# A dense chunk's constant row and sum in the tick's second third, and scatters that wait tile by tile

## Chip, cores and metric

The kernel runs on one core of a Trainium2 chip. The metric is the device time of one execution in microseconds, the median of three runs.

## What is computed

Two graph layers work on x, 100000 nodes by 64 features, over 25000 edges sorted by destination (destinations are 100000 u^2 for uniform u, so they lie densest at low nodes). The reference, cut down:

```
h = relu(layernorm(x))
hs = h * rsqrt(out_deg + 1);  agg = (segment_sum(hs[src] * mask, dst) + hs) * rsqrt(in_deg + 1)
h1 = leaky_relu(agg @ W1 + b1);  the same once more with W2, b2;  x = x + result
h = relu(layernorm(x));  w = ssp(ssp(edge_64 @ W1' ...) ...) * edge_128
s = segment_sum(h[src] * w, dst) / max(count, 1);  x = x + ssp(ssp(s @ W3 + b3) @ W4 + b4)
```

Here ssp(v) is softplus(v) - log 2. A node that no edge reaches depends on its own row alone in both layers. That is the "dense" work, done for all nodes; rows of nodes that edges reach are computed apart and written over the dense result at the end.

## The kernel before

**Dense work.** The nodes are cut into 98 chunks of 1024 (NBLK), a chunk being a tile of 128 partitions by 8 nodes by 64 features. Each chunk goes through a pipeline of ticks; tick c has three thirds, and the engines' functions `dense` (TensorE L1310, ScalarE L1647, SyncE L1837, VectorE L2076) walk through them. In tick c TensorE does in the first third the transpose of chunk c (L1243, into bank e0; only where TensorE centres), the first weight's product of chunk c-2 (`dense_w1`, L1292 and the bias rows L1295, bank d2) and the constant row of chunk c-4 (`dense_rest`, L1307, added to bank d3); in the second third it centres chunk c (`dense_cen`, L1281, bank d1) and transposes the scaled chunk c-1 (L1243); in the last third it forms the second weight's product of c-3 (`dense_w2`, L1266 and bias L1268, bank d3). For chunks 11 to 63 centring is done by VectorE instead (L2056 to L2058).

ScalarE: first third Ln and Exp for the variance of c-1 (L1630, L1631), the relu of c-4 (L1645, reads d3), the copy of the transposed chunk, the relu of c-2 (L1640, reads d2); second third the square of c (L1625) and the copy of c-1 (L1607). VectorE: first third four small steps and the scaled chunk of c-1 (`dense_hs`, L2047), then h2 of c-4 (`dense_h2`, L2068, reads d3), then h1 of c-2 (`dense_h1`, L2063); second third the variance of c (L2034); last third the output sum of c-4 (`dense_o`, L2074). The constant row waits for the relu of the same chunk, h2 for the constant row, and `dense_w2` of chunk c waits until h2 of chunk c-1 has read bank d3.

SyncE, in the first third: it stores the output of c-5 (L1831), fetches x of c+3 (L1826), and then confirms chunk c-7 (L1834 and L1835): it waits until that store has landed and raises s_stored by one.

**Edge work.** The 196 tiles of 128 edges (T), plus two columns for the rows' ends (T2 = 198), are grouped in 25 octets of 8 tiles (NO). After two opening phases come stages: B (radial network and histogram), A (first product at the edges), C (gathered second layer), D (messages and the last two products). The dense thirds are spread by count over points between the edge steps, 31 in B, 6 between A and C, 72 in C over 92 points (23 octets, four points each), 6 between C and D, and 75 in D over 112 points (28 steps, four points each); the last 116 thirds (ticks 63 to 101) follow alone, as point E. In the code of each engine a step's order is written out by hand. In D on TensorE: L1527, L1254, L1391, L1254, L1380, point 0, the W4 product, point 1, the W3 product, point 2, the transpose of the next gathered rows, point 3. On VectorE: the variance of the edges, cy (L2334), the message, point 0, the result (L2348, L2352), point 1, s1 (L2342), points 2 and 3. In C on TensorE: the transpose of cy, point 0, L1483 and L1380, point 1, the weight's product, points 2 and 3; on VectorE: points 0 and 1, cy (L2278, L2281), point 2, cx (L2289, L2294), point 3.

**Scatter.** GpSimd first gathers rows (L2385, L2394), one indirect DMA for each tile, and last scatters the 198 tiles of results over the dense output (L2456). Before an octet it waits for its result and until s_stored has reached `chunks_due` of that octet, a number that VectorE works out in the first phase (`step_due`, L853 to L859) from the last destination in the octet; the last octet waits for all 98 chunks. The number is loaded by L2452, the wait is L2453.

Of the kernel before, what the change touches and what calls it, by code (L numbers as in the profile page):

```python
# [4 lines left out]
ALU = mybir.AluOpType  # L5
# [25 lines left out]
def gnn_kernel(nc, x, src, dst, radial, edge_h, gW1, gb1, gW2, gb2,  # L31
# [66 lines left out]
    with ExitStack() as ctx:  # L98
# [31 lines left out]
        rc_slot = sb("rc_slot", [P, T2])  # L130
        root_rows = sb("root_rows", [P, 2, P])
        out_scale2 = sb("out_scale2", [P, NC])
        chunks_due = sb("chunks_due", [1, NO], I32)
        unsorted = sb("unsorted", [1, 1], I32)


# [157 lines left out]
        with ExitStack() as ph:  # L294
# [51 lines left out]
            lo_f = sb("lo_f", [P, 2, T])  # L346
            hi_f = sb("hi_f", [P, 2, T])
            row_f = sb("row_f", [P, 2, T])
            due_f = sb("due_f", [1, NO], I32)
            dst_last = sb("dst_last", [P, T + 1])  # L350
            prev_col = sb("prev_col", [P, 2])
            carr = sb("carr", [P, 2, P])
# [45 lines left out]
            with nc.Block() as block:  # L398
# [358 lines left out]
                def _(dve):  # L757
# [94 lines left out]

                    def step_due():  # L853

                        link(dve.tensor_copy(due_f[:, 0:NO - 1],
                                             dst_last[0:1, 1:(NO - 1) * J + 1].rearrange("o (n j) -> o n j", j=J)[:, :, J - 1]))
                        link(dve.tensor_scalar(due_f[:, 0:NO - 1], due_f[:, 0:NO - 1], 10, None, ALU.logical_shift_right))
                        dve.memset(chunks_due[:, NO - 1:NO], NBLK)
                        dve.tensor_scalar(chunks_due[:, 0:NO - 1], due_f[:, 0:NO - 1], 1, NBLK, ALU.add, ALU.min)  # L859

                    def step_total():

# [175 lines left out]
        HIST_LAST = NO + 2  # L1038
        VS, VG, VX, VOUT = 3, 5, 8, 3
        LEAD = VX - 5  # L1040
        CONFIRM = 2
        A_LAST, C_LAST, D_LAST = NO + 2, NO + 1, NO + 3
        points = ([("B", k, i) for k in range(HIST_LAST) for i in range(2)] + [("AC", 0, 0)]
                  + [("C", k, i) for k in range(NO - 2) for i in range(4)] + [("CD", 0, 0)]
# [18 lines left out]
        with ExitStack() as ph:  # L1063
# [170 lines left out]
            with nc.Block() as block:  # L1234
                @block.tensor
                def _(pe):
# [73 lines left out]
                    def dense(point):  # L1310
                        for m in parts[point]:
                            c = m // 3
                            if m % 3 == 0:
                                if c < NBLK and c not in by_rows:
                                    dense_t1(c)
                                if 0 <= c - 2 < NBLK:
                                    dense_w1(c - 2)
                                if 0 <= c - 4 < NBLK:
                                    dense_rest(c - 4)
                            elif m % 3 == 1:  # L1320
                                if c < NBLK and c not in by_rows:
                                    dense_cen(c)
                                if 0 <= c - 1 < NBLK:
                                    dense_t2(c - 1)
                            elif 0 <= c - 3 < NBLK:
                                dense_w2(c - 3)
# [495 lines left out]
                def _(sp):  # L1822
# [14 lines left out]
                    def dense(point):  # L1837
                        for m in parts[point]:
                            c = m // 3
                            if m % 3 == 0:  # L1840
                                if 0 <= c - 5 < NBLK:
                                    store_out(c - 5)
                                if c + LEAD < NBLK:
                                    fetch_x(c + LEAD)
                                if 0 <= c - 5 - CONFIRM < NBLK:
                                    confirm(c - 5 - CONFIRM)

                    def edges(to, v, signal, o):
                        if o == NO - 1:
# [156 lines left out]
                        dense(("D", k, 3))  # L2006
                    dense(("E", 0, 0))
                    for c in range(TICKS - 5, NBLK):
                        store_out(c)
                    for c in range(TICKS - 5 - CONFIRM, NBLK):  # L2010
                        confirm(c)
                    sp.wait_ge(s_sc, 16 * T2)

# [1 line left out]
                def _(dve):  # L2015
# [60 lines left out]
                    def dense(point):  # L2076
                        for m in parts[point]:
                            c = m // 3
                            if m % 3 == 0:
                                if 0 <= c - 1 < NBLK:  # L2080
                                    dense_hs(c - 1)
                                if 0 <= c - 4 < NBLK:
                                    dense_h2(c - 4)
                                if 0 <= c - 2 < NBLK:
                                    dense_h1(c - 2)
                                if c in by_rows:
                                    dense_centre(c)
                            elif m % 3 == 1:
                                if c < NBLK:
                                    dense_var(c)  # L2090
                            elif 0 <= c - 4 < NBLK:
                                dense_o(c - 4)
# [282 lines left out]
                def _(pool):  # L2375
# [73 lines left out]

                    for o in range(NO):  # L2450
                        pool.wait_ge(S["res"], o + 1)
                        pool.wait_ge(s_stored, pool.value_load(chunks_due[:, o:o + 1], min_val=1, max_val=NBLK))  # L2452
                        pool.sem_inc(s_turn, 1)  # L2453
                        for t in range(nt2(o)):
                            n = o * J + t
                            pool.indirect_dma_start(  # L2456
                                out, bass.IndirectOffsetOnAxis(ap=out_u[:, n:n + 1], axis=0),
                                res[:, n, :], None,
                                bounds_check=last_node, oob_is_err=False).then_inc(s_sc, 16)
# [27 lines left out]
```

## Time and profile before

| what | value |
|---|---|
| median of 3 runs | 1792.34 us (1788.96 to 1795.77) |
| profiled execution, its own time | 1791.1 us |
| its span | 1789.5 us |
| busy: TensorE matmul | 1373.3 us (77%) |
| busy: VectorE | 1242.0 us (69%) |
| busy: GpSimd | 1251.0 us (70%) |
| busy: ScalarE | 821.1 us (46%) |

The span runs from the first to the last instruction of the profiled execution; its own time holds also what lies around it. PE is TensorE's matmul, PEld its weight load, DVE VectorE, ACT ScalarE, POOL GpSimd, SP SyncE. A busy share is a mean over stages that have different limits.

### The profile page before, as it was taken

Reading aid. Unit: us, or ns where it says so; the run is one execution under the profiler, and the core shown is the slowest. Engines: PE = TensorE matmul, PEld = TensorE weight load, DVE = VectorE, ACT = ScalarE, POOL = GpSimd, SP = SyncE. Lnnn points to the kernel's source line nnn. Section 1 sums busy time; section 2 is a strip of 40 time slices with the busy share of each in tenths; the row PEclk is TensorE's granted clock in tenths of the full one; section 3 lists DMA queues with packets and bytes.
Section 4 is the critical chain, followed back from the end, with each engine's and each line's share of the span. In section 5 each row is a group of like instructions: output and inputs, shape, how many; then the busy total and the mean of one; then the engine's idle time right before and its main releaser. Section 6 shows DMA issues by size and latency. Waiting matters only on the chain.

```text
span 1789.5 us, 27428 instructions
## 1 busy us (share of the span) xinstructions
PE 1373.3 (77%) x8615; PEld 1056.0 (59%) x8615; DVE 1242.0 (69%) x2998; ACT 821.1 (46%) x1906; POOL 1251.0 (70%) x1211
## 2 busy tenths in 40 slices
PE   3799885567556688888877678967887887779993
PEld 1466553335434467767666556746777776657772
DVE  6999873138678866666667567856675676688883
ACT  0233324465455444444333233424565565566662
POOL 5888777477777777777077777547777567776733
PEclk9899997678788799999888889979898899899997
DMA  1232233687677467777576557854453544233431
GB/s 47 52 69 56 69 71 71 193 240 218 183 203 213 122 150 178 180 177 167 135 202 175 163 164 195 221 146 112 135 144 101 129 136 116 64 109 130 138 110 47
DMA packets 446072, 247.49 MB, mean 138 GB/s; under 512 B 363261, under 2 KB 391228, under 8 KB 445780
## 3 DMA queue, kind: packets, MB, share of 16 engines
q1 hardware_dynamic: 408168, 214.47, 43.6%
q0 software_dynamic: 37760, 31.26, 7.6%
q8 instruction: 71, 1.16, 0.3%
q14 instruction: 73, 0.60, 0.1%
HBM read 155.46 MB, written 91.69 MB: 138 GB/s over the span
## 4 chain that ended last, share of the span: by engine, by line
PE 37%; POOL 18%; issue 11%; ACT 7%; DVE 7%; DMA 1%; POOLq 0%; ACTq 0%; DVEq 0%; SPq 0%
POOL p_cio L2385 11%; POOL p_xs L2394 6%; PE bank_e L1391 5%; PE bank_fl L1380 4%; PE bank_e L1266 4%; PE bank_e L1243 3%; PE bank_d L1266 3%; PE bank_d L1281 2%; PE bank_d L1292 2%; PE bank_e L1527 2%; PE bank_e L1483 2%; PE bank_d L1254 2%; PE bank_e L1444 1%; PE bank_e L1416 1%; PE bank_e L1429 1%
## 5 line engine op out<-in xcount | busy, mean ns | idle before, releaser
L2394 POOL DMA_INDIRECT p_xs<-table_x,p_code_x x196 | 205.4, 1048 | 109.8 <-issue 57.6
L522 POOL DMA_INDIRECT p_own<-in_x_dram,p_dst_u x198 | 237.1, 1198 | 64.3 <-issue 60.0
L2456 POOL DMA_INDIRECT out_dram<-p_res,out_u x198 | 204.2, 1031 | 110.1 <-issue 62.8
L2394 POOL DMA_INDIRECT p_xs<-table_h,p_code_c x196 | 204.2, 1042 | 99.1 <-issue 59.4
L2385 POOL DMA_INDIRECT p_cio<-table_c,row_u x196 | 197.4, 1007 | 80.6 <-issue 59.4
L2394 POOL DMA_INDIRECT p_xs<-in_x_dram,src_u x196 | 197.7, 1009 | 59.7 <-issue 59.7
L620 PE MATMUL bank<-p_hot_hi,p_hot_lo 128*128 128x392 f16 x784 | 150.7, 341 | 21.0 <-DVE p_hot_hi L965 20.5
L620 PEld LDWEIGHTS bank<-p_hot_hi,p_hot_lo 128*128 128x128 f16 x784 | 76.0, 100 | 89.1 <-DVE p_hot_hi L965 35.0
L1266 PE MATMUL bank_d<-gW,p_h1T 128*128 128x128 f32 x784 | 112.9, 291 | 2.7 <-DVE p_h L2068 2.6
L1266 PEld LDWEIGHTS bank_d<-gW,p_h1T 128*128 128x128 f32 x784 | 106.7, 207 | 4.8 <-issue 4.0
L1292 PE MATMUL bank_d<-p_hsT,gW 128*128 128x512 f32 x196 | 103.9, 612 | 4.0 <-ACT p_hsT L1607 4.0
L1391 PE MATMUL bank_e<-p_y,p_seg 128*128 128x64 f32 (+1 forms) x784 | 101.5, 287 | 0.0
L1391 PEld LDWEIGHTS bank_e<-p_y,p_seg 128*128 128x128 f32 x784 | 100.8, 208 | 0.0
L1607 ACT ACTIVATE p_res<-bank_e 128x512 f32<-128x512 f32 (+1 forms) x75 | 44.2, 589 | 107.6 <-PE bank_e L1335 99.2
L2034 DVE TENSOR_REDUCE p_var<-p_sq 128x8 f32<-128x512 f32 x98 | 67.0, 683 | 36.5 <-ACT p_sq L1625 35.6
L2068 DVE SCALAR_TENSOR_TENSOR p_h<-bank_d,p_rel 128x512 f32<-128x512 f32 x98 | 67.3, 687 | 33.9 <-PE bank_d L1307 31.4
L1640 ACT ACTIVATE p_rel<-bank_d 128x512 f32<-128x512 f32 x98 | 58.2, 594 | 53.4 <-PE bank_d L1295 53.4
L1380 PE MATMUL bank_fl<-p_seg,p_y 128*128 128x100 f32 x392 | 77.4, 352 | 0.0
L1243 PE MATMUL bank_e<-ident,p_hs 128*128 128x128 f32 x392 | 66.6, 297 | 13.4 <-DVE p_hs L2047 8.2
L1307 PE MATMUL bank_d<-bias,ones 65*128 65x512 bf16 x98 | 39.8, 406 | 47.2 <-ACT p_rel L1645 47.2
L1625 ACT ACTIVATE p_sq<-p_xT 128x512 f32<-128x512 f32 x53 | 33.2, 627 | 80.0 <-DVE p_xT L2058 79.9
L1483 PE MATMUL bank_e<-p_xs,p_seg 128*128 128x128 f32 (+1 forms) x392 | 59.0, 316 | 12.1 <-DMA p_xs<-table_h,p_code_c 12.1
(379 smaller groups left out, 3680.6 us busy)
## 6 DMA issues: line engine op xcount, KB each, us to landing
p_seg<-seg_d SPq DMA_DIRECT2D x72, 512.0 KB, 5.3
p_xin<-in_x_dram SPq DMA_DIRECT2D x97, 256.0 KB, 3.1
out_dram<-p_ot SPq DMA_DIRECT2D x97, 256.0 KB
p_res<-in_edge_attr_dram SPq DMA_DIRECT2D x24, 512.0 KB
p_res<-dst_rows SPq DMA_DIRECT2D x24, 512.0 KB, 6.4
seg_d<-p_seg SPq DMA_DIRECT2D x24, 512.0 KB, 7.0
table_h<-p_res SPq DMA_DIRECT2D x48, 256.0 KB, 3.8
table_x<-p_res SPq DMA_DIRECT2D x48, 256.0 KB, 3.9
```

What stands on the lines that cost most here:

```text
L522: pool.indirect_dma_start(own[:, o % VO, t * D:(t + 1) * D], None, x, bass.IndirectOffsetOnAxis(ap=dst_u[:, n:n + 1], axis=0), bounds_chec ...
L620: last = pe.matmul(bank[b][:, 0:HC], hot_lo[:, n % GROUP, b // 2, (b % 2) * P:(b % 2 + 1) * P], hot_hi[:, n % GROUP, b // 2, :], start=Fal ...
L1243: last = pe.transpose(e0[:, q * P:(q + 1) * P], rows[:, q * P:(q + 1) * P], ident[:])
L1266: pe.matmul(to[:, q * P:(q + 1) * P], rows[:, q * P:(q + 1) * P], w[:], start=(q == 0), stop=False, skip_group_check=True)
L1292: pe.matmul(d2[:], gW1_2[:], hsT[:], start=True, stop=False, skip_group_check=True)
L1380: last = pe.matmul(fl[:, at:at + 4 * (REPEAT // 2)].rearrange("p (r t k) -> p r t k", t=2, k=2), rows(q), seg[:, g % VS, 2 * q:2 * q + 2, ...
L1391: last = pe.matmul(e3[:, t * D:to], seg[:, g % VS, t, :], y[:, o % 2, t // 2, at:at + to - t * D], start=(t == 0), stop=False, skip_group_ ...
L1483: last = pe.matmul(e3[:, t * D:to], seg[:, (2 * NO + o) % VS, t, :], xs[:, g % VG, t * D:to], start=True, stop=True)
L2068: dve.scalar_tensor_tensor(h2[:], d3[:], SLOPE, rel2[:], ALU.mult, ALU.add).then_inc(S["h2"], 1)
L2385: pool.indirect_dma_start(cio[:, n, :], None, table_c, bass.IndirectOffsetOnAxis(ap=row_u[:, n:n + 1], axis=0), bounds_check=last_c, oob_i ...
L2394: pool.indirect_dma_start(xs[:, g % VG, t * D:(t + 1) * D], None, table, bass.IndirectOffsetOnAxis(ap=rows[:, n:n + 1], axis=0), bounds_ch ...
L2456: pool.indirect_dma_start(out, bass.IndirectOffsetOnAxis(ap=out_u[:, n:n + 1], axis=0), res[:, n, :], None, bounds_check=last_node, oob_is ...
```

## The change

The constant row moves on TensorE, and h2 on VectorE, from the first to the second third. SyncE confirms chunk c-6 instead of c-7, ahead of the tick's store and fetch. GpSimd waits tile by tile in the last two octets, by a due number for each tile.

```diff
-        chunks_due = sb("chunks_due", [1, NO], I32)
+        chunks_due = sb("chunks_due", [1, T2], I32)
...
-            due_f = sb("due_f", [1, NO], I32)
+            due_f = sb("due_f", [1, T - 1], I32)
...
-                        link(dve.tensor_copy(due_f[:, 0:NO - 1],
-                                             dst_last[0:1, 1:(NO - 1) * J + 1].rearrange("o (n j) -> o n j", j=J)[:, :, J - 1]))
-                        link(dve.tensor_scalar(due_f[:, 0:NO - 1], due_f[:, 0:NO - 1], 10, None, ALU.logical_shift_right))
-                        dve.memset(chunks_due[:, NO - 1:NO], NBLK)
-                        dve.tensor_scalar(chunks_due[:, 0:NO - 1], due_f[:, 0:NO - 1], 1, NBLK, ALU.add, ALU.min)
+                        link(dve.tensor_copy(due_f[:], dst_last[0:1, 1:T]))
+                        link(dve.tensor_scalar(due_f[:], due_f[:], 10, None, ALU.logical_shift_right))
+                        dve.memset(chunks_due[:, T - 1:T2], NBLK)
+                        dve.tensor_scalar(chunks_due[:, 0:T - 1], due_f[:], 1, NBLK, ALU.add, ALU.min)
...
-        CONFIRM = 2
+        CONFIRM = 1
...
                                 if 0 <= c - 2 < NBLK:
                                     dense_w1(c - 2)
+                            elif m % 3 == 1:
                                 if 0 <= c - 4 < NBLK:
                                     dense_rest(c - 4)
-                            elif m % 3 == 1:
                                 if c < NBLK and c not in by_rows:
                                     dense_cen(c)
...
                             if m % 3 == 0:
+                                if 0 <= c - 5 - CONFIRM < NBLK:
+                                    confirm(c - 5 - CONFIRM)
                                 if 0 <= c - 5 < NBLK:
                                     store_out(c - 5)
                                 if c + LEAD < NBLK:
                                     fetch_x(c + LEAD)
-                                if 0 <= c - 5 - CONFIRM < NBLK:
-                                    confirm(c - 5 - CONFIRM)
...
                     for c in range(TICKS - 5, NBLK):
+                        confirm(c - CONFIRM)
                         store_out(c)
-                    for c in range(TICKS - 5 - CONFIRM, NBLK):
+                    for c in range(NBLK - CONFIRM, NBLK):
                         confirm(c)
...
                                 if 0 <= c - 1 < NBLK:
                                     dense_hs(c - 1)
-                                if 0 <= c - 4 < NBLK:
-                                    dense_h2(c - 4)
                                 if 0 <= c - 2 < NBLK:
                                     dense_h1(c - 2)
                                 if c in by_rows:
                                     dense_centre(c)
                             elif m % 3 == 1:
+                                if 0 <= c - 4 < NBLK:
+                                    dense_h2(c - 4)
                                 if c < NBLK:
                                     dense_var(c)
...
-                        pool.wait_ge(s_stored, pool.value_load(chunks_due[:, o:o + 1], min_val=1, max_val=NBLK))
-                        pool.sem_inc(s_turn, 1)
                         for t in range(nt2(o)):
                             n = o * J + t
+                            if o >= NO - 2 or t == 0:
+                                due = n if o >= NO - 2 else n + J - 1
+                                pool.wait_ge(s_stored, pool.value_load(chunks_due[:, due:due + 1], min_val=1, max_val=NBLK))
+                                pool.sem_inc(s_turn, 1)
                             pool.indirect_dma_start(
```

## Rows read from the trace of the kernel before

**Rows 1.** Stages: window, busy us of PE, PEld, DVE, ACT, POOL, granted clock, DMA.

```profile
894.00:1212.00 318.00, 243.06 (x1517) 200.58 (x1515) 219.28 (x452) 105.69 (x226) 223.89 (x215) 0.88 0.66 181
1212.00:1592.00 380.00, 301.51 (x1982) 262.61 (x1983) 256.45 (x539) 219.53 (x441) 277.46 (x266) 0.89 0.42 114
1592.00:1790.00 198.00, 165.57 (x1131) 119.89 (x1129) 141.44 (x321) 111.93 (x245) 108.46 (x106) 0.93 0.34 109
```

**Rows 2.** The output's tile from 1596 to 1753: ns min/median/max, first and last start.

```profile
L2074 DVE TENSOR_TENSOR p_ot<-p_h,p_xin x34: 680/680/682, 1596.6 to 1752.8; 128x512 f32<-128x512 f32 x34
```

**Rows 3.** Timeline of one tick of the tail: start, duration, engine, line [idle before].

```profile
1605.03 1.06 PE L1266 MATMUL bank_d<-gW,p_h1T 128*128 128x128 f32 x8
...
1607.54 0.39 PE L1295 MATMUL bank_d<-ioT,b_diag 64*128 64x128 bf16 x4
...
1607.97 0.60 ACT L1640 ACTIVATE p_rel<-bank_d 128x512 f32<-128x512 f32 x1 [0.31 <-PE bank_d L1295]
...
1608.29 0.69 DVE L2068 SCALAR_TENSOR_TENSOR p_h<-bank_d,p_rel 128x512 f32<-128x512 f32 x1
...
1608.90 0.68 DVE L2063 SCALAR_TENSOR_TENSOR p_h1T<-bank_d,p_rel 128x512 f32<-128x512 f32 x1
...
1609.76 1.06 PE L1266 MATMUL bank_d<-gW,p_h1T 128*128 128x128 f32 x8
```

**Rows 4.** Timeline of the end, and behind it two pieces of the chain.

```profile
1755.69 1.13 PE L1266 MATMUL bank_d<-gW,p_h1T 128*128 128x128 f32 x8
...
1758.58 0.69 DVE L2068 SCALAR_TENSOR_TENSOR p_h<-bank_d,p_rel 128x512 f32<-128x512 f32 x1 [1.84 <-PE bank_d L1307]
...
1759.42 1.13 PE L1266 MATMUL bank_d<-gW,p_h1T 128*128 128x128 f32 x8 [0.88 <-DVE p_h L2068]
...
1764.52 0.98 POOL L2456 DMA_INDIRECT out_dram<-p_res,out_u  x1 [22.73 <-SPq L1835]
...
1766.12 0.69 DVE L2074 TENSOR_TENSOR p_ot<-p_h,p_xin 128x512 f32<-128x512 f32 x1
...
1781.25 0.98 POOL L2456 DMA_INDIRECT out_dram<-p_res,out_u  x1 [0.30 <-issue]
...
1766.84 2.02 DMA out_dram<-p_ot
...
1769.67 0.98 POOL out_dram L2456
```

**Rows 5.** Loads of the due numbers by tile, and a VectorE conversion of 196 elements.

```profile
L2452 POOLq TENSOR_LOAD <-chunks_due x25: 283/288/585, 1462.6 to 1767.6; - x25
...
42.08 0.26 DVE L846 CAST out_u<-p_next_f 128x196 uint32<-128x196 f32 x1
```

**Rows 6.** Waits: us in total, times, longest; message stage, then gather stage.

```profile
PE bank_d L1307 <- ACT p_rel L1645: 34.9, 19, 2.6
...
DVE p_h L2068 <- PE bank_d L1307: 21.2, 8, 4.3
```

**Rows 7.** Timeline of two steps of the message stage.

```profile
1519.82 0.39 PE L1307 MATMUL bank_d<-bias,ones 65*128 65x512 bf16 x1 [1.83 <-ACT p_rel L1645]
...
1521.36 0.60 ACT L1674 ACTIVATE p_pa<-bank_e 128x512 f32<-128x512 f32 x1 [1.11 <-PE bank_e L1268]
...
1490.53 0.69 DVE L2342 SCALAR_TENSOR_TENSOR p_s<-bank_e,p_pa 128x512 f32<-128x512 f32 x1 [0.17 <-ACT p_pa L1676]
...
1492.05 1.16 PE L1527 MATMUL bank_e<-center,p_axT 128*128 128x128 f32 x8 [2.39 <-ACT p_axT L1614]
```

**Rows 8.** Timeline of the gather stage, one octet, and GpSimd's wait behind the gathers.

```profile
1093.88 1.06 PE L1266 MATMUL bank_d<-gW,p_h1T 128*128 128x128 f32 x8
...
1095.97 0.69 DVE L2281 TENSOR_TENSOR p_cy<-p_cy,ii_slot 128x512 f32<-128x512 f32 x1
...
1096.72 0.66 PE L1243 MATMUL bank_e<-ident,p_cy 128*128 128x128 f32 x4 [1.57 <-DVE p_cy L2281]
...
1181.59 0.99 POOL L2394 DMA_INDIRECT p_xs<-table_x,p_code_x  x1 [28.91 <-DMA table_x<-p_res]
```

## The prediction

> **What bounds the kernel now.** I read the stages first [rows 1]. The gather stage (894 to 1212 us) and the message stage (1212 to 1592) mix dense work into steps for edges; from 1592 on only dense chunks and scatters are left. TensorE (PE) is busiest in all three, with 243 of 318, 302 of 380 and 166 of 198 us, and full in none: the time is set by loops that run from engine to engine.
>
> The dense tail is regular. From 1596.6 to 1752.8 us 34 output sums follow one another [rows 2], so a chunk takes (1752.8 - 1596.6)/33 = 4.73 us. The loop behind that runs through one PSUM bank: centring, ScalarE's square, DVE's variance, two small ScalarE functions, four small DVE ones, the scaled chunk, centring again. In that order PE is given the second weight's product (L1266 into bank_d) at 1605.03 and at 1609.76 [rows 3], and waits for nothing before it: DVE's sum h2 (L2068) ended at 1608.29 + 0.69 = 1608.98.
>
> The end is another chain. GpSimd's first scatter of octet 23 starts at 1764.52 after 22.73 us idle, released by SyncE's confirmation that chunk 94 is stored; 14 scatters follow at (1781.25 - 1764.52)/13 = 1.287 us [rows 4]. The last dense sum starts at 1766.12, so its store lands (1766.84 + 2.02 = 1768.86) while scatters are still queued. What bounds the end is thus the late start of octet 23, not the last chunk.
>
> **Scatter waits tile by tile, and confirmation one tick earlier.** By the destinations drawn, the 128-edge tiles 184 to 193 are due after 88, 89, and so on to 97 stored chunks, tiles 194 and 195 and the two columns of row ends (196, 197) after all 98. So octet 23 (tiles 184 to 191, now due at 95 as a whole) gives GpSimd about one tile a tick, no backlog stands at the end, and after the last confirmation four scatters remain. Last dense sum ends at 1766.12 + 0.69 = 1766.81. Store to landing is 2.02; from landing to a scatter's start I take 1769.67 - 1768.87 = 0.80 [rows 4]. Then three pitches: the last scatter starts 0.03 + 2.02 + 0.80 + 3 x 1.287 = 6.7 us after the dense end, where it is 1781.25 - 1766.81 = 14.4 now. That is **-7.7 us**. What lies behind the last scatter (to 1789.5) stays.
> Its costs: 13 more loads of a due number, 0.288 us each [rows 5]. The last of the 25 begins at 1767.6, over 7 us before octet 24's first scatter (six scatters before 1781.25 inclusive: 1774.8), so the queue reads ahead and a load lies beside a scatter. After a stall it can't: 0 to 3 x 0.29 = 0.9 us, I take 0. The due numbers themselves (three DVE steps, 195 elements for 24) lengthen the first phase: a conversion of 196 elements takes 0.26 [rows 5], so at most 0.8 and at least nothing is added, I take half; **+0.4**. SyncE now waits for a store of one tick ago ahead of the next store and fetch; a landing of 2.02 is inside a tick of 4.73, and ticks are longer elsewhere, so 0. Queued behind it are the store, the fetch three chunks ahead and all edge loads; it would cost only with landings over a tick.
> The Trainium skill ("DMA: Bandwidth & Descriptors", Anatomy of one DMA) warns that the receipt of a write can take surprisingly long, above all to HBM. The sum by a doubled receipt would be 2 us worse; the one landing shown here is 2.02, and I keep it.
>
> **The move in the dense tail.** There PE's own order stays as it is (L1292, L1295, constant row L1307, centring follow each other in either version), but DVE's becomes h1, h2 instead of h2, h1. The second weight's product of chunk c-3 overwrites the bank that h2 of c-4 reads, so it must wait for it. Now h2 stands behind h1, h1 behind ScalarE's relu (L1640), that behind PE's L1295, and that behind the previous second product. This closes a new loop. From one L1266 at 1605.03 to L1295's end 1607.54 + 0.39 = 1607.93 is 2.90 us; relu starts 0.04 later and takes 0.60; h1 0.03 later; h2 0.61 behind h1's start, as two DVE operations stand now (1608.29, 1608.90); h2 takes 0.69; PE starts 0.15 later (1759.42 less 1758.58 + 0.69) [rows 3, 4]. Sum 2.90 + 0.64 + 0.03 + 0.61 + 0.69 + 0.15 = **5.02 us**, against 4.73. The old loop still needs 4.73, so the new one sets the tick: +0.29 x 33 = 9.6 us. The variance isn't pushed: h2 is issued at about 4.2, so variance could go at 4.8, while the square ends no earlier. In the last ticks centring and transposes fall away, and the product spacing of 3.73 (1755.69 to 1759.42) becomes 5.02 - 0.44 = 4.58, the one before grows by 0.65 likewise: +1.5. Together **+11.1 us**.
> The spacing in DVE is the term to doubt: a row shows 0.61 for an operation of 0.69. The Trainium skill ("VectorE: DVE Perf Modes", The DRAIN you can't avoid) says that the next operation doesn't start until the pipe is empty; by that the tick would be 5.10 and the tail 2.6 us worse. The row decides for a pair without a wait between.
>
> **The move in the message stage.** 75 thirds are spread over 112 points, so in a pattern of nine steps. Before, PE waited for ScalarE's relu before the constant row: 34.9 us, 19 times [rows 6]; in 11 of these, as I count them along the chain, the chain passes through it. At 1519.82 the row and then an edge product stand behind it, the softplus at 1521.36; moved, the softplus follows ScalarE's other relu instead, some 0.95 us sooner [rows 7]. Before a centring it is up to 1.3, before a transpose 0.4. In 10 more places, counted likewise, h2's 0.61 on DVE is in front of h1 on the chain. In full: 11 x 0.9 + 10 x 0.6 = 16 us gained.
> Against that stands the same new wait. Where the second and last third fall in one step behind the softplus results, h2 stands behind DVE's s1. As in the step at 1490: s1 started at 1490.53, so h2 at 1491.1 and PE's product, which now runs well before, at 1491.9; it takes 1.1, and the centring that started at 1492.05 goes at about 1492.9 [rows 7]: 0.8 lost, in three steps of 25; in two more, 1.1. Loss 4.6, upper bound 1.9 x 8 = 15. When one path of a loop gets shorter the next takes over, so I book two thirds of the gain: 10.6 - 4.6 = **-6**; ends -11 and +15.
>
> **The move in the gather stage.** GpSimd's gathers end at 1152.7, and it then waits 28.9 us for the edge work [rows 8], so this stage's end is set by PE and DVE and its changes show. h2 waits for PE on DVE there 21.2 us in 8 places [rows 6], mostly off the chain. Gains: h2 falls into DVE's wait for the square in four late steps (0.6 each), constant row off PE's path twice (1.0), h1 0.25 sooner four times: 5.4. Losses: in octets 15 to 18 h2 lands behind the octet's cy on DVE. The product that ran at 1093.88 waits until cy's second step (1095.97) and h2 are through, about 1097.2, and the transpose of 1096.72 stands behind it [rows 8]: 1.7 x 4 = 6.8. Net **+1.4**, ends -5 and +7. Earlier stages are bound by GpSimd's gathers: 0.
>
> **Sum.** -7.7 + 0.4 + 11.1 - 6 + 1.4 = -0.8 us against the profiled execution of 1791.1; that lies 1.2 under the median 1792.34. Forecast: no measurable change, **1791 us**. (About 0.5%, 9 us, is what a measurement can tell from none.)
>
> **Rivals.**
> The new loop in the tail doesn't form (h2 is hidden, tick 4.73): -7.7 + 0.4 - 6 + 1.4 = -12, 1780 us. For it: DVE's own work in a tick is far below 4.73 us, 142 us being busy in the last stage's 198 [rows 1]. Against: each link stands in a row. 0.12.
> Removed waits come back in full (message -11, gather -2): -9.2, 1783 us. Against: ScalarE takes over. 0.12.
> Slower: PE's new wait for h2 in the mixed stages costs its upper bound (15 + 6.8) and no removed wait gives anything: 11.1 - 7.3 + 22 = +26, 1818 us; it decides from where losses exceed gains by 10 us (1801). For it: the products' results are wanted at once by steps behind on PE, at whatever clock is granted (0.88 and 0.89 there). 0.17.
> The tail's scatter end doesn't shorten, because stores land late or loads can't read ahead: -0.8 + 7.7 = +7, 1799. 0.08.
> DVE's spacing by the skill's rule would give 1794: 0.05. My forecast keeps 0.46.
> Faster over 0.5% 0.22, within 0.61, slower 0.17. The range takes the tail at both bounds, half the ends of the mixed stages and the run spread: 1780 to 1803.
>
> **What would show it.** In the new trace: output sums in the tail 5.02 apart, PE idle 0.5 before L1266 with h2 as releaser; four scatters behind the last confirmation; PE's wait for L1645 before the constant row near zero and a new one for h2 of some 5 to 10 us before 1592. A tick of 4.73, or a message stage over 10 us shorter or longer, proves me wrong.

## The result: slower by 1.4%, and the profile after

The changed kernel takes 1818.01 us in the median (1813.34 to 1825.67, 4 runs), the kernel before 1793.64 in the same comparison: a ratio of 1.0144, 95% interval 1.0102 to 1.0186. The profiled execution took 1816.32 us, its span is 1814.7, 25.2 over the span before.

The stages first, as in [rows 1]; the columns are the same.

```profile
896.00:1216.00 320.00, 244.49 (x1485) 199.56 (x1486) 215.19 (x441) 103.30 (x219) 226.51 (x215) 0.86 0.67 179
1216.00:1610.00 394.00, 320.01 (x2019) 274.81 (x2019) 258.85 (x554) 221.22 (x448) 281.88 (x272) 0.86 0.41 112
1610.00:1815.00 205.00, 167.83 (x1132) 122.54 (x1131) 138.31 (x316) 115.88 (x244) 99.97 (x101) 0.94 0.32 103
```

The message stage is 14 us longer and the tail 7. One figure is to be seen beside the lengths: PE's time for one matmul. In the message stage it was 301.51/1982 = 152.1 ns and is 320.01/2019 = 158.5 ns; the granted clock fell from 0.89 to 0.86. In the gather stage it went from 160.2 to 164.6 ns, clock 0.88 to 0.86. Taken from the first edge variance of the message stage (L2313) to the 25th, so that the same work is compared, the stage took 340.2 us before, with PE busy 273.2, and takes 349.0, with PE busy 285.7. PE is busy 12.5 us longer for the same products, and idle 3.7 us less.

The tail: the output's tile, chunk by chunk, against [rows 2], and one tick as in [rows 3].

```profile
L2074 DVE TENSOR_TENSOR p_ot<-p_h,p_xin x34: 680/682/706, 1615.1 to 1782.3; 128x512 f32<-128x512 f32 x34
```

```profile
1639.81 1.13 PE L1265 MATMUL bank_d<-gW,p_h1T 128*128 128x128 f32 x8 [0.45 <-DVE p_h L2068]
...
1642.39 0.39 PE L1294 MATMUL bank_d<-ioT,b_diag 64*128 64x128 bf16 x4
...
1642.82 0.60 ACT L1639 ACTIVATE p_rel<-bank_d 128x512 f32<-128x512 f32 x1 [0.53 <-PE bank_d L1294]
...
1643.45 0.69 DVE L2063 SCALAR_TENSOR_TENSOR p_h1T<-bank_d,p_rel 128x512 f32<-128x512 f32 x1 [1.07 <-ACT p_rel L1639]
...
1644.06 0.68 DVE L2068 SCALAR_TENSOR_TENSOR p_h<-bank_d,p_rel 128x512 f32<-128x512 f32 x1
...
1644.89 1.13 PE L1265 MATMUL bank_d<-gW,p_h1T 128*128 128x128 f32 x8 [0.45 <-DVE p_h L2068]
```

The tick is (1782.3 - 1615.1)/33 = 5.07 us (4.73 before). The loop forecast is there link by link: the product, L1294 ending 2.97 behind its start, relu 0.04 later for 0.60, h1 0.03 later, h2 0.61 behind h1's start, 0.68 long, PE again 0.15 later. The 0.45 idle before the product names h2.

The end, against [rows 4]:

```profile
1794.49 2.04 PE L1265 MATMUL bank_d<-gW,p_h1T 128*128 128x128 f32 x8 [0.87 <-DVE p_h L2068]
...
1798.58 0.98 POOL L2458 DMA_INDIRECT out_dram<-p_res,out_u  x1 [2.65 <-SPq L1834]
1799.02 0.69 DVE L2074 TENSOR_TENSOR p_ot<-p_h,p_xin 128x512 f32<-128x512 f32 x1
1802.62 0.98 POOL L2458 DMA_INDIRECT out_dram<-p_res,out_u  x1 [3.06 <-SPq L1834]
...
1806.48 0.98 POOL L2458 DMA_INDIRECT out_dram<-p_res,out_u  x1 [0.30 <-issue]
```

GpSimd now keeps up with the chunks. Four scatters follow the last confirmation; the last starts 1806.48 - 1799.71 = 6.8 us after the dense end, where it was 14.4. The last product takes 2.04 us where [rows 4] have 1.13.

The waits of PE in the message stage (1205 to 1610), against [rows 6]: microseconds in total, times, longest.

```profile
PE bank_d L1265 <- DVE p_h L2068: 29.1, 11, 3.5
PE bank_e L1526 <- ACT p_axT L1613: 17.2, 13, 2.7
PE bank_e L1242 <- DVE p_hs L2047: 11.9, 10, 1.8
PE bank_d L1306 <- ACT p_rel L1644: 7.9, 6, 2.3
```

and of the kernel before (1205 to 1600):

```profile
PE bank_e L1527 <- ACT p_axT L1614: 31.2, 16, 3.4
PE bank_e L1243 <- DVE p_hs L2047: 3.1, 6, 1.4
```

The wait for relu, 34.9 us before, is 7.9. In its place stands one of 29.1 us, in 11 places, that did not exist in this stage: the second weight's product waits for h2. It is not idle time on top of the old: the wait for the copy that the edges' centring needs (p_axT) fell from 31.2 to 17.2 us. What changed is which work stands behind PE's wait. Before, in six of the nine edge steps that are concerned, the second product ran first and PE then waited 2.4 to 3.0 us for the copy; now PE waits first, and the product and its bias stand between that wait and the centring. What h2 stands behind on VectorE is in the timeline of two of the 11 places:

```profile
1487.62 0.69 DVE L2352 TENSOR_TENSOR p_res<-p_pq,p_hself 128x512 f32<-128x512 f32 x1
...
1488.23 0.68 DVE L2068 SCALAR_TENSOR_TENSOR p_h<-bank_d,p_rel 128x512 f32<-128x512 f32 x1
...
1489.06 1.25 PE L1265 MATMUL bank_d<-gW,p_h1T 128*128 128x128 f32 x8 [2.04 <-DVE p_h L2068]
...
1503.40 0.69 DVE L2342 SCALAR_TENSOR_TENSOR p_s<-bank_e,p_pa 128x512 f32<-128x512 f32 x1 [0.48 <-ACT p_pa L1675]
...
1504.01 0.68 DVE L2068 SCALAR_TENSOR_TENSOR p_h<-bank_d,p_rel 128x512 f32<-128x512 f32 x1
...
1504.84 2.04 PE L1265 MATMUL bank_d<-gW,p_h1T 128*128 128x128 f32 x8 [3.21 <-DVE p_h L2068]
...
1506.67 0.63 PE L1267 MATMUL bank_d<-bias,ones 65*128 65x512 bf16 x1
...
1507.10 1.91 PE L1526 MATMUL bank_e<-center,p_axT 128*128 128x128 f32 x8
...
1509.05 0.60 ACT L1779 ACTIVATE p_asqT<-bank_e 128x512 f32<-128x512 f32 x1 [4.19 <-PE bank_e L1526]
```

The step at 1503 is the one that the prediction worked out at 1490 [rows 7]. There ScalarE's square of the centred edges started at

```profile
1493.24 0.60 ACT L1780 ACTIVATE p_asqT<-bank_e 128x512 f32<-128x512 f32 x1 [1.25 <-PE bank_e L1527]
```

that is 1493.24 - 1490.53 = 2.71 us behind s1; now it is 1509.05 - 1503.40 = 5.65. The loss of 2.94 has four parts. The product starts 1.44 behind s1, forecast 1.37. Then it takes 2.04 instead of 1.06 and its bias 0.63 instead of 0.38, so the centring starts 3.70 behind s1, forecast 2.37. The centring takes 1.91 instead of 1.16 [rows 7]. The windows of these two stretches, columns as above, and behind them one around another wait of 3.21 us:

```profile
1504.00:1509.00 5.00, 4.16 (x18) 4.04 (x19) 1.88 (x4) 0.86 (x2) 3.88 (x4) 0.50 0.38 118
1371.00:1376.00 5.00, 3.75 (x33) 3.75 (x34) 2.98 (x5) 2.49 (x6) 3.78 (x5) 1.00 0.26 82
```

and of the kernel before around 1490:

```profile
1488.00:1493.00 5.00, 2.61 (x22) 2.22 (x21) 4.18 (x7) 3.93 (x7) 3.78 (x5) 1.00 0.05 11
```

Behind the wait at 1501 to 1504 the granted clock is 0.50, PE's lower level (1.2 GHz), where the kernel before had 1.00 (2.4 GHz) in the same step. It isn't so behind every wait: at 1372 the clock stayed at 1.00, and the product took 1.13. That step gives the price without the slow clock:

```profile
1370.81 0.69 DVE L2342 SCALAR_TENSOR_TENSOR p_s<-bank_e,p_pa 128x512 f32<-128x512 f32 x1 [0.48 <-ACT p_pa L1675]
...
1374.52 0.60 ACT L1779 ACTIVATE p_asqT<-bank_e 128x512 f32<-128x512 f32 x1 [2.25 <-PE bank_e L1526]
```

The square starts 3.71 us behind s1, 1.00 later than the 2.71 of before, where the step at 1503 loses 2.94.

Of the 11 products behind the new wait seven took 1.56 to 2.05 us and four 1.13 to 1.25. The slow work can also begin later: of the nine edge centrings behind these products eight took 1.70 to 2.07 us, three of them behind a product of 1.13 to 1.25, and only the one at 1373 took 1.05. In the same nine steps of the kernel before eight took 1.06 to 1.16 and one 2.08. A wait of this length alone does not decide it. Before, PE waited 2.39 to 3.43 us ahead of an edge centring nine times in this stage; five of these centrings took 1.16 us and four 1.82 to 2.08. Two of them:

```profile
1344.96 2.08 PE L1527 MATMUL bank_e<-center,p_axT 128*128 128x128 f32 x8 [2.98 <-ACT p_axT L1614]
...
1478.79 1.16 PE L1527 MATMUL bank_e<-center,p_axT 128*128 128x128 f32 x8 [2.99 <-ACT p_axT L1614]
```

**Where the 25.2 us are.** The starts of like instructions in the two traces, taken apart: the first edge variance of the message stage (L2313) is 5.7 us later; from there to the last of the 25 another 8.8 are lost; to the first row of the tail's output 4.0; the tail's 33 ticks 167.2 for 156.2, 11.0; its last ticks 3.4 (1782.3 to 1799.02, before 1752.8 to 1766.12); the scatter end gives 7.6. Sum 25.3. Inside the message steps the shift goes 5.7, 10.6, 13.0, 14.7 over the first four variances, back to 11.0 by the tenth, to 14.2 in one step, back to 8.1 by the nineteenth, and to 15.8 by the twenty-second. The product waits in three groups of successive steps (1211, 1228, 1243; 1339, 1356, 1372; 1472, 1489, 1505). The first and the third group cost 9.0 and 7.7 us. The middle one costs 0.1 in all (11.0 to 11.1): it rises by 3.3 and falls again, for there the kernel before was slow itself: the second and third step of this group took it 16.4 us each, those of the third group 13.9 and 13.3; the centring of 2.08 us shown above stands in one of them. In the other 15 steps the move gives back 3.7 + 2.9 + 1.3 = 8.0 us.

### The profile page after: what moved, and what is told of

It is laid out like the page before. It is cut to its first block, busy times and chain, and to the rows that moved or that the text cites. A ratio compares the mean times of both kernels' runs of the same rounds, so it can differ in the third digit from the quotient of the medians.

```text
span 1814.7 us, 27477 instructions
## 1 busy us (share of the span) xinstructions
PE 1396.7 (77%) x8615; PEld 1068.4 (59%) x8615; DVE 1236.9 (68%) x2998; ACT 824.2 (45%) x1906; POOL 1251.0 (69%) x1211
## 3 DMA queue, kind: packets, MB, share of 16 engines
q8 instruction: 71, 1.16, 0.3%
## 4 chain that ended last, share of the span: by engine, by line
PE 36%; POOL 14%; issue 11%; DVE 10%; ACT 8%; DMA 1%; POOLq 0%; DVEq 0%; ACTq 0%; SPq 0%
POOL p_cio L2385 10%; PE bank_d L1265 5%; PE bank_e L1390 5%; PE bank_fl L1379 4%; POOL p_xs L2394 4%; PE bank_e L1265 4%; PE bank_d L1291 2%; DVE p_h L2068 2%; PE bank_e L1242 2%; PE bank_e L1526 2%; ACT p_rel L1639 2%; PE bank_d L1253 2%; PE bank_e L1482 2%; PE bank_e L1443 1%; PE bank_e L1415 1%
## 5 line engine op out<-in xcount | busy, mean ns | idle before, releaser
L1265 PE MATMUL bank_d<-gW,p_h1T 128*128 128x128 f32 x784 | 123.5, 307 | 66.2 <-DVE p_h L2068 66.1
L1265 PEld LDWEIGHTS bank_d<-gW,p_h1T 128*128 128x128 f32 x784 | 110.8, 215 | 81.4 <-issue 55.2
L2063 DVE SCALAR_TENSOR_TENSOR p_h1T<-bank_d,p_rel 128x512 f32<-128x512 f32 x98 | 67.4, 687 | 80.7 <-ACT p_rel L1639 80.5
L1639 ACT ACTIVATE p_rel<-bank_d 128x512 f32<-128x512 f32 x98 | 58.3, 595 | 70.9 <-PE bank_d L1294 69.0
L2068 DVE SCALAR_TENSOR_TENSOR p_h<-bank_d,p_rel 128x512 f32<-128x512 f32 x98 | 66.9, 683 | 14.2 <-PE bank_d L1306 13.8
L1644 ACT ACTIVATE p_rel<-bank_d 128x512 f32<-128x512 f32 x98 | 57.8, 589 | 40.0 <-PE bank_d L1267 39.5
L1242 PEld LDWEIGHTS bank_e<-ident,p_hs 128*128 128x128 f32 x392 | 49.8, 150 | 35.1 <-DVE p_hs L2047 27.0
L1356 PE MATMUL bank_e<-p_res 128*128 128x198 f16 x196 | 25.8, 284 | 57.4 <-DVE p_res L2159 57.3
```

The lines of the kernel that those rows point to most:

```text
L1242: last = pe.transpose(e0[:, q * P:(q + 1) * P], rows[:, q * P:(q + 1) * P], ident[:])
L1265: pe.matmul(to[:, q * P:(q + 1) * P], rows[:, q * P:(q + 1) * P], w[:], start=(q == 0), stop=False, skip_group_check=True)
L1639: act.activation(rel[:], d2[:], ACT.Relu, scale=1.0 - SLOPE).then_inc(S["rl"], 1)
L2068: dve.scalar_tensor_tensor(h2[:], d3[:], SLOPE, rel2[:], ALU.mult, ALU.add).then_inc(S["h2"], 1)
```

## The experiments

"Moved" is the new place of the constant row (PE) and h2 (VectorE). The first four kernels keep the scatter's waits tile by tile and the earlier confirmation, and move only in the ticks named. They ran on one chip, the kernel before at 1793.16 us.

**undo_move: nothing moved.**

```diff
+        def rest_second(c):
+
+            return False
...
+                                if 0 <= c - 4 < NBLK and not rest_second(c):
+                                    dense_rest(c - 4)
                             elif m % 3 == 1:
-                                if 0 <= c - 4 < NBLK:
+                                if 0 <= c - 4 < NBLK and rest_second(c):
                                     dense_rest(c - 4)
```

VectorE has the same with `h2_second` and `dense_h2`; c is the tick.

> The constant row and h2 are back in the first third everywhere; the tile waits and the earlier confirmation stay. Theory (all of the loss is TensorE's new wait for h2): 7 to 8 us under the kernel before, about 1786, last scatter 6.7 to 6.9 us behind the last dense sum, tail tick 4.73. Rival (SyncE's confirmation, now ahead of each store and fetch, or the loads of due numbers carry part of the loss): above 1795, with the messages stage still longer than before.

1785.2 us (1780.2 to 1790.33, 10 runs), ratio 0.9967 (0.995 to 0.9984). The scatter part alone is a gain of 5.9 us; the move costs the rest. The last scatter starts 6.8 us behind the last dense sum's end, as in the changed kernel.

**tail_only: moved in ticks from 64.** Both functions:

```diff
+            return c >= 64
```

> Row and h2 moved only from chunk tick 64 on, where TensorE's own order does not change. Theory: tick 5.07 as in the changed kernel against 4.73, 11 to 12 us over undo_move, about 1798; nothing before 1592 us changes. Rival (the tail's slower tick comes from a lower granted clock or from disturbed stages before it): tick near 4.73, under 1790.

1800.82 us, ratio 1.0044 (1.002 to 1.0068): 0.0077 over undo_move, 13.8 us. The products of the tail start 5.07 us apart.

**msg_only: moved in ticks 38 to 63**, the same edit with another condition.

> Moved only in ticks 38 to 63, the messages stage. Theory: TensorE waits for h2 2 to 3.5 us some ten times there, and the granted clock is low behind each wait; 10 to 15 us over undo_move, about 1798. Rival (as I predicted: removed waits outweigh the new ones): 6 us under undo_move, about 1780. Second rival (the stage's loss was inherited from the gather stage): equal to undo_move.

1801.57 us, ratio 1.004 (1.0015 to 1.0065): 13.1 us over undo_move. The wait of 11 places is there, with nothing moved before or behind the stage:

```profile
PE bank_d L1274 <- DVE p_h L2079: 28.8, 11, 3.4
...
PE bank_d L1315 <- ACT p_rel L1655: 7.9, 6, 2.3
```

From the first to the last edge variance it takes 351.5 us with PE busy 285.9; undo_move takes 339.6 with PE busy 272.9. PE's busy time grows by 13.0 and its idle time shrinks by 1.1, as in the changed kernel.

**gather_only: moved in ticks 12 to 37.**

> Moved only in ticks 12 to 37, the gather stage. Theory: TensorE waits 3 us twice and 0.6 twice for h2, 1.5 to 4 us over undo_move, about 1789. Rival (gains and losses cancel or GpSimd's gathers cover it): equal to undo_move, 1786.

1789.24 us, ratio 0.998 (0.9956 to 1.0004): 2.3 us over undo_move, uncertain by 5. The parts add up: -5.9 + 13.8 + 13.1 + 2.3 = 23.3 of the 25.8 us that the ratio of the whole change gives.

Four kernels on a second chip, with the kernel before at 1796.69.

**msg_h2: in ticks 38 to 63 only h2 moved**, the constant row stays in the first third.

```diff
+        def rest_second(c):
+
+            return False
+
+        def h2_second(c):
+
+            return 38 <= c < 64
```

> In ticks 38 to 63 only h2 moves to the second third; the constant row stays in the first. Theory (the whole loss of the messages stage is TensorE's product waiting for a late h2, and the constant row's move gives some time back): as long as msg_only or a few us longer, 1800 to 1806. Rival (the constant row's move is what costs, by sitting in front of the transpose): near undo_move, 1785.

1807.37 us (1798.11 to 1816.94), ratio 1.0066 (1.0039 to 1.0092). h2's move alone brings the whole loss. That the row's move gives anything back isn't shown: 1.0066 against 1.004 is 4.7 us, uncertain by 7, and the stage takes 350.8 us here and 351.5 in msg_only. This kernel still waits 34.4 us for the relu, and PE is busy only 278.8 us: against undo_move 5.9 us busy and 5.3 idle were added, where msg_only added 13.0 of busy time alone. The loss therefore does not hang on slower products only. The row moved alone was not run.

**tail_two_banks: moved in the tail, and the second product of every other chunk from 65 on goes to e3**, a bank that the edge work has left, so that it needs h2 of two chunks before. TWO is 64.

```diff
-                        need(pe, S["h2"], c)
-                        weigh(d3, h1T[:, c % 2], gW2_2, 0, J).then_inc(S["w2d"], 1)
+                        need(pe, S["h2"], c if c <= TWO else c - 1)
+                        if c == TWO + 1:
+                            pe.wait_ge(S["f"], NO)
+                        weigh(bank3(c), h1T[:, c % 2], gW2_2, 0, J).then_inc(S["w2d"], 1)
```

> As tail_only, but from chunk 65 on the second product goes to two PSUM banks in turn, so that it needs h2 of the chunk before the last only. Theory (the new loop closes through that one bank): tick back to 4.73, 1785 to 1787, TensorE's wait for h2 gone. Rival (h1 later on VectorE, or the order on VectorE itself, makes the tick): tick stays at 5.07, 1800.

1787.27 us, ratio 0.9946 (0.9914 to 0.9979), where the same move with one bank gave 1.0044. Its output row in the tail:

```profile
L2092 DVE TENSOR_TENSOR p_ot<-p_h,p_xin x33: 680/681/736, 1598.2 to 1750.7; 128x512 f32<-128x512 f32 x33
```

A tick of 152.5/32 = 4.77 us: with the bank free the tail is back at the old tick, and PE's wait for h2 in it (1600 to 1760) is 0.9 us where tail_only has 13.9. The cause in the tail is the one bank.

**undo_two_centres: nothing moved, and centring alternates between d1 and e1 from chunk 65 on.**

```diff
-                        need(pe, S["hs"], c)
+                        need(pe, S["hs"], c if c <= FIRST else c - 1)
...
-                            last = pe.matmul(d1[:, q * P:(q + 1) * P], xT[:, q * P:(q + 1) * P], center2[:],
+                            last = pe.matmul(bank1(c)[:, q * P:(q + 1) * P], xT[:, q * P:(q + 1) * P], center2[:],
```

> As undo_move, but from chunk 65 on centring goes to two PSUM banks in turn. Theory (the tick of 4.73 is the loop centring, square, variance, scale, next centring through one bank): the loop opens, TensorE's own order with 4.46 sets the tick, 33 x 0.27 = 9 us less, 1776. Rival (TensorE is the bound of the tick already, or VectorE takes over): tick 4.7, 1785.

1775.53 us (1766.08 to 1780.38, 4 runs), ratio 0.9884 (0.9837 to 0.9931).

```profile
L2092 DVE TENSOR_TENSOR p_ot<-p_h,p_xin x34: 680/682/750, 1589.2 to 1734.3; 128x512 f32<-128x512 f32 x34
```

The tick is 145.1/33 = 4.40. The old loop, centring to scaled chunk through one bank, was indeed what set 4.73, and this version beats both kernels.

**confirm_old: nothing moved, and SyncE as before** (CONFIRM = 2, confirmation behind the tick's store and fetch).

```diff
-        CONFIRM = 1
...
+        CONFIRM = 2
...
-                                if 0 <= c - 5 - CONFIRM < NBLK:
-                                    confirm(c - 5 - CONFIRM)
                                 if 0 <= c - 5 < NBLK:
                                     store_out(c - 5)
                                 if c + LEAD < NBLK:
                                     fetch_x(c + LEAD)
+                                if 0 <= c - 5 - CONFIRM < NBLK:
+                                    confirm(c - 5 - CONFIRM)
```

> As undo_move, but SyncE's order of before with confirmation a tick later; only the tile waits remain. Theory (the gain at the end is from the tile waits, because the last store's landing and four scatters set it either way): equal to undo_move within 2 us, 1785. Rival (the earlier confirmation carries the gain): 4 to 5 us over undo_move, 1790.

1787.83 us, ratio 0.9953 (0.993 to 0.9976), against 0.9967 for undo_move. The waits tile by tile bring the gain; the earlier confirmation shows none. In the profile of this kernel the message stage takes only 333.1 us (undo_move 339.6): the middle group of three steps takes 37.6 us where undo_move and the kernel before take 43.3, with its centrings at 1.16. So a single profile can differ by this much in nearly the same code.

The last four test what a wait of PE costs. They put small products (128x24, into columns that no result uses) between the product's wait for h1 and its wait for h2 in nine ticks; that work is added and has no result. First with sixteen, on a third chip, the kernel before at 1792.08.

```diff
+                        if c in (35, 36, 37, 43, 44, 45, 51, 52, 53):
+                            for _ in range(16):
+                                pe.matmul(fl[:, 488:512], ident[:], ident[:, 0:24], start=True, stop=True)
                         need(pe, S["h2"], c)
```

**msg_busy (on msg_only).**

> As msg_only, and in the nine ticks where TensorE waits for h2 in front of the second product, 16 small products (identity against 24 columns, into unused columns of bank fl) are put in front of that wait. They add work but no result. Theory (part of the price is that the granted clock falls to half behind each idle stretch, so that the product and centring behind it take 2.0 instead of 1.1 us): the clock stays up behind the waits and the kernel is 3 to 6 us faster than msg_only, 1796. Rival (the wait alone is the price): equal to msg_only or 1 to 2 us slower, 1802.

1806.96 us, ratio 1.0082 (1.005 to 1.0114), slower than msg_only's 1.004, against the theory and by more than the rival allowed. Sixteen (the trace counts two for each) take 3.65 us or more, longer than the wait that they should fill, so PE no longer waits there. Still six of the nine products behind them took 1.77 to 2.06 us, as here:

```profile
1488.22 3.65 PE L1312 MATMUL bank_fl<-ident 128*128 128x24 f32 x32
1491.72 1.88 PE L1274 MATMUL bank_d<-gW,p_h1T 128*128 128x128 f32 x8
```

These small products did not keep the clock at its upper level, and an idle stretch directly ahead is not needed for a slow product.

**undo_busy (on undo_move).**

> The control: the same 16 small products in the same nine ticks of undo_move, where TensorE does not wait for h2. Both theories: they cost their own time where TensorE is on the chain, 0 to 12 us over undo_move, 1785 to 1797. Should it be faster than undo_move, msg_busy tells of TensorE's clock in general and not of the waits for h2.

1808.81 us, ratio 1.0079 (1.0054 to 1.0104): 20 us over undo_move, 2.2 for each group, more than the 12 that were allowed; against 7.5 over msg_only, where PE was idle in these places. In undo_move too PE is idle near by: in six of the nine places it waits 2.4 to 3.0 us for the copy, close behind the product and its bias. Sixteen small products are longer than that.

The same with seven, on a fourth chip, the kernel before at 1792.98.

**msg_busy7.**

> The move in the message stage alone, as in the kernel of that name, with seven small products (0.23 us each by the sixteen that took 3.65, so 1.6 us) put between the product's wait for h1 and its wait for h2 in nine ticks; they go to columns that no result uses. They are now shorter than the wait for h2 (1.7 to 3.4 us), so in themselves they should cost nothing. Theory (the price of a wait is its idle time and then a product and a centring at the lower granted clock, 2.0 and 1.9 us for 1.06 and 1.16): the products behind the nine waits shorten by some 0.9 us each, the kernel is 4 to 8 us faster than the move in the message stage alone, ratio near 1.000. Rival (only the idle time counts, or the clock doesn't rise by so little work): the time of the move in the message stage alone, ratio 1.004, product behind the wait still 2.0 us.

1793.21 us (1789.08 to 1799.05, 12 runs), ratio 0.9999 (0.998 to 1.0018): about 7 us faster than msg_only by the ratios, with more work. Two of the nine places:

```profile
1480.00 1.64 PE L1312 MATMUL bank_fl<-ident 128*128 128x24 f32 x14
...
1482.11 1.16 PE L1274 MATMUL bank_d<-gW,p_h1T 128*128 128x128 f32 x8 [0.47 <-DVE p_h L2082]
...
1483.50 1.16 PE L1540 MATMUL bank_e<-center,p_axT 128*128 128x128 f32 x8
...
1493.18 1.64 PE L1312 MATMUL bank_fl<-ident 128*128 128x24 f32 x14
...
1496.46 2.06 PE L1274 MATMUL bank_d<-gW,p_h1T 128*128 128x128 f32 x8 [1.65 <-DVE p_h L2082]
```

**undo_busy7.**

> The control: the same seven small products in the kernel whose row and h2 stand in the first third. Where PE waits for nothing there they cost their own 1.6 us each if PE is on the path that sets the time: up to 9 x 1.6 = 14 us over that kernel's ratio of 0.9967, so 1.004 to 1.005. Where other engines set the time in these places, under 4 us, ratio below 0.999.

1785.99 us (1782.08 to 1793.23, 12 runs), ratio 0.996 (0.9942 to 0.9979), beside undo_move's 0.9967: here the same products cost nothing. They fill idle time here as well: the wait for the copy ahead of the edges' centring falls from 31.0 us in undo_move to 20.7.

What follows is less than the theory says. In the step where msg_only waits 2.04 us, 0.47 idle is left, and product and centring run in 1.16 us each; in msg_only they take 1.22 and 1.96. With 1.65 us idle left, the product still took 2.06. Over the nine places the product went from 1.55 to 1.43 us in the mean and the centring from 1.98 to 1.66, 3.9 us in all, where 0.9 us for each product was expected. The waits for h2 themselves are no shorter (13.8 us idle in all plus 9 times 1.64 is 28.6, where 28.8 stood). From the first to the last edge variance msg_busy7 takes 343.5 us and msg_only 351.5, undo_busy7 339.8 and undo_move 339.6, each by one profile. By the ratios 0.0041 x 1793 = 7.4 us came back, uncertain by 5.6; less the 1.3 by which the control moved it is 6, uncertain by 7, and the kernels compared ran on different chips. So a gain from the filled waits is likely but not shown clear of noise, and what sets PE's clock stays open. How much of the 13 us of the message stage is the slower clock is not settled.

## Why the prediction was wrong

It gave 1791.0 us (1780 to 1803) and put 0.17 on slower; 1818.01 came. Taken by its own terms:

**Scatter waits, -7.7: right.** The last scatter starts 6.8 us behind the dense end, forecast 6.7, and the two kernels with this part alone are 5.9 and 8.4 us faster than the kernel before. The confirmation's 0 held (confirm_old). The +0.4 for the longer list of due numbers is too small for any run here to show. The long receipt of a write to HBM, of which the Trainium skill ("DMA: Bandwidth & Descriptors", Anatomy of one DMA) warns, did not show: from the last sum's end at 1799.71 to the scatter at 1802.62 are 2.91 us for store, landing and wait, forecast 0.03 + 2.02 + 0.80 = 2.85.

**Dense tail, +11.1: mechanism right, size short by 3.** The trace has 11.0 + 3.4 = 14.4, tail_only 13.8, and tail_two_banks shows the cause by taking it away. Of the missing 3.3 us, 0.05 a tick is mostly the product itself, 1.13 us behind a stall where I took the 1.06 of a product that waits for nothing; times 33 that is 1.4 over my 9.6. The other 1.9 are in the last ticks, 3.4 where I had 1.5: the last output sum starts 4.53 us behind the last product's start, 3.40 before, for the product takes 2.04 us and its bias 0.63, at the lower granted clock, and that is 1.1 of them. The VectorE spacing that I named as the term to doubt stood at 0.61 again, for operations of 0.69. The Trainium skill ("VectorE: DVE Perf Modes", The DRAIN you can't avoid) says that the next operation doesn't start until the pipe is empty, which would have been 0.69 or more; but the same paragraph adds that an operation that is not held starts earlier, which the prediction left out, and 0.61 for 0.69 agrees with that. The tick came 0.05 above my 5.02, but not by that link.

**Gather stage, +1.4: not contradicted.** gather_only gives +2.3, uncertain by 5. Its losses, 1.7 us in four places, don't describe what came: in the trace PE waits for h2 in 12 places of this stage (890 to 1205), 17.9 us in all. That the net lies near the forecast may be luck. The 5.7 us by which the message stage starts later in the trace are no measure of it: msg_only, which moves nothing before tick 38, starts it 5.2 later than undo_move, and tail_only, which moves nothing before tick 64, 7.9 later.

**Message stage, -6: this step failed.** The runs say +13.1 and the trace 8.8 + 4.0 = +12.8. The term that failed is the loss, put at "0.8 lost, in three steps of 25; in two more, 1.1", 4.6 in all, with an upper bound of 15. The nine steps with a waiting product cost 9.0 + 0.1 + 7.7 = 16.8 us, 1.9 for each, and 4.0 more come behind the last step, where the other two such products stand: 20.8. Of the gain, 10.6 booked, 8.0 show between these steps, and 20.8 - 8.0 is the stage's loss. That the gain comes from the waits that were removed is not shown: msg_h2, which keeps the wait for the relu, takes as long. The loss failed twice.
First, the count. The prediction asked where h2 lands behind s1. The trace after has h2 behind s1 in three of the 11 places only (1242, 1371, 1504); in five it stands behind the result pair L2348 and L2352, which waits for a softplus too (1338, 1356, 1471, 1488, 1598), in one behind the message (L2325, 1210) and in two behind VectorE's own centring of the first third (L2056 to L2058, 1227 and 1606). The point between result and s1 is a place for the second third as good as the one behind s1, and the trace of before shows both (the variance L2034 behind L2352 at 1476 and behind s1 at 1491).
Second, the price. In the step worked out the product came when forecast (1.44 behind s1 for 1.37), but at half speed, and the centring behind it as well: 2.94 us for 0.8. In the like step at 1372, at full speed, the loss is 1.00, so the path was right and the clock is what it left out. The prediction took 1.06 and 1.16 from rows without a stall ahead of the product, though it named the granted clock among what spoke for the slower rival.

The slower rival (upper bounds, 1818) is what happened in time, and its mechanism, a new wait of PE for h2 in the mixed stages, is the true one. That its sum came within a microsecond is partly luck: it held that no removed wait gives anything, where the steps without the new wait got 8.0 us shorter, and let the gather stage lose 6.8, where 2.3 were measured, and its tail was 3.3 short. The mark that the prediction set for itself, a message stage over 10 us longer, was met; "5 to 10 us" of new waits for h2 before 1592 were 41.2, in 21 places, and the wait for the relu, "near zero", is 7.9.

## What to carry to other kernels

When a step is moved down an in-order queue, list every place that it can fall into, and for each the work that it will stand behind and who waits for it (here the bank's next writer); one place worked out well and multiplied is not enough. Then ask which work ran in the engine's idle time before and stands behind the wait now: here PE's idle time in the message stage did not grow, and the stage got longer all the same. A buffer that is read last in one tick and written early in the next closes a loop: alternating it with a bank that is free by then gave the time back (tail_two_banks), and the same done to the loop that really set the tick (undo_two_centres) made 1775.5 us, the fastest of these kernels. The work behind a new wait of PE is to be priced at both clocks: here 1.0 us at the upper and 2.9 at the lower for the same step.

## What the runs showed of the hardware that was not expected

Waits of TensorE of 2 to 3.5 us were followed by slow work often, but not always. Behind the new waits of the message stage seven of 11 products of eight 128x128 matmuls took 1.56 to 2.05 us for 1.06, and eight of nine of the next such groups 1.70 to 2.07 for 1.16; behind nine waits of 2.39 to 3.43 us in the kernel before only four groups of nine were slow. In the tail, where the waits are 0.45 us in each tick, the clock stayed up, but in its last ticks, with little work between waits of 0.87 and 1.78, the last product took 2.04. Sixteen small products (128x24) without any wait did not keep the clock up: the product right behind them took 1.77 to 2.06 us in six of nine places. What these matmuls did just before, idle or busy, thus doesn't foretell the level here, and its rule stays open. Granted clock and PE time also differ between executions of nearly the same code: PE's busy time was 1370.4 us in undo_move and 1349.9 in confirm_old, so a difference in busy time between two profiles is no proof by itself.
